# Matmuls without a reader beside the first maximum units

### What is the reference?

```python
q = split_heads(_tlin(x, w_q, s_q, b_q))          # k and v alike
scores = jnp.einsum('bhqd,bhkd->bhqk', q, k) / jnp.sqrt(jnp.float32(HEAD))
attn = jax.nn.softmax(scores, axis=-1)
ctx = jnp.einsum('bhqk,bhkd->bhqd', attn, v)
...
x = _layernorm(x + _L0_attn_ref(x, ...))
logits = xt @ Wr + br
pr, idx = jax.lax.top_k(logits, 2)
w = jax.nn.softmax(pr, axis=-1)
for e in range(8):
    h = silu(xt @ W1[e] + b1[e]) * (xt @ W2[e] + b2[e])
    y = y + (h @ W3[e] + b3[e]) * cw[:, e:e + 1]
x = _layernorm(x + y)
```

### What was edited?

One unread matmul is issued after each of the first six maximum units of block 0, two after each of the other 26, and two after each of the eight units of block 1 that run alone: 6 + 52 + 16 = 74 in all. They have the shape of a maximum unit (72 rows, 128 columns of weights, 512 columns moving), write `score[0]` and `score[1]`, wait for nothing and signal nothing. The wait for the last copy out of the `score` banks (`qk_kept`) moves ahead of the first unit.

```diff
+            def keep_running(n):
+                for extra in range(1 if n < 6 else 2):
+                    nc.tensor.matmul(score[extra][:, 0, :], q_rows[0][0:ROWS, 0:P], k_rows[0][0:ROWS, 0, 0:HALF],
+                                     start=True, stop=True)
...
             pe.wait_ge(rows_ready[0], ROWS_DMAS * 16)
+            pe.wait_ge(s["qk_kept"], len(CHUNKS))
             for i in range(MAX_BLOCKS):
                 max_block(0, 0, i)
+                keep_running(i)
             max_T(0)
             pe.wait_ge(rows_ready[1], ROWS_DMAS * 16)
             for i in range(AHEAD_FIRST):
                 max_block(1, 1, i)
-            pe.wait_ge(s["qk_kept"], len(CHUNKS))
+                keep_running(MAX_BLOCKS + i)
```

### Where does the old version spend its time?

How to read it: one execution, slowest core, us unless ns; L and a number is a source line. 1 busy time by engine, 2 the same in 40 slices (tenths; PEclk the granted TensorE clock), 3 DMA queues, 4 the chain that set the end, 5 groups by cost and what they waited for, 6 DMA issues and landing times.

```text
span 1123.4 us, 20424 instructions
## 1 busy us (share of the span) xinstructions
PE 1056.5 (94%) x6383; PEld 454.1 (40%) x6383; DVE 903.5 (80%) x2465; ACT 681.7 (61%) x1018; POOL 378.0 (34%) x781
## 2 busy tenths in 40 slices
PE   8799999999999999999999999999999999999980
PEld 4112222222223222222223222222222799999980
DVE  4867888888888888888888888888885677776656
ACT  5025666666666666666666666666668755555544
POOL 7412231222323222222333222222233455553333
PEclk9659999999999999999999999999999999999995
DMA  6511251114213311112211111112103444454426
GB/s 188 161 28 52 70 136 33 38 39 129 50 40 92 83 38 38 38 38 54 52 39 40 40 38 38 38 39 42 33 6 87 160 155 158 158 174 163 165 98 224
DMA packets 56932, 92.37 MB, mean 82 GB/s; under 512 B 12422, under 2 KB 33542, under 8 KB 54518
## 3 DMA queue, kind: packets, MB, share of 16 engines
q1 hardware_dynamic: 50524, 80.68, 25.9%
q0 software_dynamic: 4720, 9.99, 2.7%
q10 hardware_dynamic: 1584, 0.41, 0.2%
HBM read 48.68 MB, written 18.37 MB: 60 GB/s over the span
## 4 chain that ended last, share of the span: by engine, by line
PE 82%; DVE 10%; issue 2%; SPq 2%; DMA 2%; ACT 1%; POOL 1%; ACTq 0%; DVEq 0%; POOLq 0%
PE block_ps L402 25%; PE acc L427 22%; PE score L416 17%; PE score L563 9%; DVE block_max L755 7%; PE acc L573 2%; PE block_ps L573 2%; PE misc L435 1%; SPq L373 1%; DMA bias_q<-in_b_q 1%; PE misc L444 1%; DVE stats L1072 1%; PE score L470 1%; SPq L375 1%; PE block_ps L555 1%
## 5 line engine op out<-in xcount | busy, mean ns | idle before, releaser
L755 DVE TENSOR_REDUCE block_max<-block_ps 128x1 f32<-128x512 f32 x1024 | 664.9, 682 | 110.0 <-PE block_ps L402 105.4
L675 ACT ACTIVATE probs<-score 128x1024 f32<-128x1024 f32 x512 | 500.1, 1022 | 271.4 <-PE score L416 271.3
L427 PE MATMUL acc<-probs,v_grp 128*9 128x512 f32 x2048 | 271.1, 602 | 0.0
L402 PE MATMUL block_ps<-k_mem,q_mem 72*128 72x512 bf16 x512 | 201.6, 410 | 13.3 <-DVE block_max L755 6.2
L402 PE MATMUL block_ps<-spare,q_mem 72*128 72x512 bf16 x512 | 188.9, 385 | 8.1 <-DVE block_max L755 2.2
L416 PE MATMUL score<-q_mem,k_mem 75*128 75x512 bf16 x512 | 157.3, 389 | 0.0
L416 PE MATMUL score<-q_mem,spare 75*128 75x512 bf16 x512 | 151.5, 379 | 0.3 <-ACT probs L675 0.2
L402 PEld LDWEIGHTS block_ps<-k_mem,q_mem 72*128 72x128 bf16 x512 | 48.0, 100 | 221.4 <-DVE block_max L755 205.5
L402 PEld LDWEIGHTS block_ps<-spare,q_mem 72*128 72x128 bf16 x512 | 47.1, 98 | 208.5 <-DVE block_max L755 203.5
L563 PE MATMUL score<-xT_s,k_mem 128*128 128x128 f32 x952 | 119.7, 277 | 2.9 <-issue 2.8
L563 PEld LDWEIGHTS score<-xT_s,k_mem 128*128 128x128 f32 x952 | 111.9, 192 | 5.5 <-issue 4.6
(11 more groups left out here) (168 smaller groups left out, 996.4 us busy)
## 6 DMA issues: line engine op xcount, KB each, us to landing
k_mem<-wb SPq DMA_DIRECT2D x48, 324.0 KB
q_mem<-q_dram SPq DMA_DIRECT2D x32, 288.0 KB
k_mem<-k_dram SPq DMA_DIRECT2D x48, 192.0 KB
spare<-k_dram SPq DMA_DIRECT2D x48, 192.0 KB
x_s<-x_disp SPq DMA_DIRECT2D x71, 65.0 KB
spare<-y_disp SPq DMA_DIRECT2D x8, 512.0 KB, 6.7
q_mem<-wb SPq DMA_DIRECT2D x12, 324.0 KB
x_all<-wb SPq DMA_DIRECT2D x11, 324.0 KB
```

What stands on the lines that cost most here:

```text
L402: nc.tensor.matmul(block_ps[n][:, :], q_rows[slot][0:ROWS, q:q + P], k_rows[slot][0:ROWS, h, n * HALF:(n + 1) * HALF], start=True, stop=Tr ...
L427: ins = nc.tensor.matmul(acc[32 * h:32 * h + VW, :], v_grp[slot][:, kt, h, :], probs[:, kt % 2, h, :], start=(kt == 0), stop=(kt == KT - 1 ...
L675: nc.scalar.activation(probs[:, kt % 2, 2 * pr:2 * pr + 2, :], score[pr][:, :, :], ACT.Exp, scale=SCALE).then_inc(exp_done[pr], 1)
L755: nc.vector.tensor_reduce(block_max[:, odd, i % 2, i // 2:i // 2 + 1], block_ps[i % 2][:, :], AX.X, ALU.max).then_inc(s["max_done"], 1)
```

### What were the times without the change?

| what | value |
|---|---|
| executions | 1118.74, 1123.98, 1128.10 us |
| the profiled execution, its own time | 1125.07 us |
| its span in the profile | 1123.4 us |
| TensorE busy, share of the span | 1056.5 us, 94% |
| VectorE busy, share of the span | 903.5 us, 80% |
| 32 reductions of block 0, alone | 31.44 to 53.24 us |
| eight units of block 1, alone | 54.86 to 60.98 us |
| granted clock, 40.0 to 44.0 us | 0.50 |
| granted clock, 84.5 to 88.9 us | 0.50 |
| granted clock, 88.9 to 94.3 us | 0.99 |

### Faster or slower?

New time over old: 1.0207, so slower.

The kernel after takes 1147.76 us, the median of four executions (1142.75 to 1148.89), against 1123.7 us for the kernel before (four executions, 1118.74 to 1128.1). The ratio is 1.0207 with a 95% interval of 1.0155 to 1.0259: slower by about 24 us. The profiled execution took 1147.52 us, with a span of 1145.9 us.

What follows compares the result with a forecast made beforehand. The prediction took the matmul-to-VectorE-reduction loop to bound the units and TensorE at half clock block 0's steps. About 10 us from steps plus 1 to 1.5 from units gave 1124 - 11 = 1113 us, range 1109 to 1129.

Steps and rivals of the forecast that it cites:

- What bounds the stretch: From 31 to 53 us the matmul-to-reduction loop bounds, VectorE busy 3.69 of 4 us; in block 0's steps TensorE bounds.
- That the clock holds: With added matmuls beside the units, TensorE keeps the full clock into block 0, whose steps take 3.8 instead of 6.4 us.
- the added work fits beside a reduction: At the units, three matmuls take 0.65 us at full clock, below the 0.68 us of an average first-block reduction.
- That the clock goes with density: About 34 us, just after matmuls become sparse, TensorE's clock falls from 1.00 to 0.50 and stays there into the loop.
- The sum, if the clock holds: Whole kernel: about 10 us from block 0's steps and 1 to 1.5 us from the units, 1124 - 11 = 1113 us.
- The 10 us from the steps: About four block 0 steps at full clock: three save 2.5 us each, a part step 2.3, the opening step 0.4.
- 1 to 1.5 us: Gain over 40 units from a pace of 0.65 us in place of 0.68 to 0.70 us.
- The other side: The clock falls despite the added matmuls and block 0 stays slow: 1128 us or some 1140 us; slower by over 1%: 0.18.
- The rival: Clock falls among the first units, three matmuls taking 1.28 us: some 1140 us; chance of over 1% slower 0.18.
- The milder case: Clock falls in the 2.12 us wait before the transpose; eight units behind take 1.28 instead of 0.70 us: 1128 us.
- The moved wait: Moving the wait ahead of the first unit costs nothing, because ScalarE's last copy ends before that unit starts.

### Why was the prediction wrong?

The main cause of the slowdown: the clock was already lost when the unread matmuls began to pile up, and they could not bring it back, so each of them cost 0.43 us on the engine that now set the pace. TensorE waited 1.93 us for the rows of the first unit (a unit is one matmul and the VectorE reduction that frees its bank), its granted clock went from 1.00 to 0.50 (2.4 to 1.2 GHz) about 2 us behind that wait, and a unit with two unread matmuls took 1.28 us in place of 0.70. The 32 units of the first block lost 15.2 us, the eight units of the second block that run alone 4.6 us, and the steps behind them 2.4 us more because the clock came back at 114 us and not at 89 us. Filling that wait with ten more unread matmuls and the one ahead of the transpose of the maxima with eight, with nothing else altered, brought the ratio to the kernel before from 1.0207 to 0.9934 (1147.8 and 1111.9 us, on different chips); going down to one unread matmul per unit gave 0.85 us per unit, a ratio of 1.0057 and 1129.1 us.

- **What bounds the stretch.** It was said that the loop from matmul to reduction bounds the units before the change, and TensorE the first steps behind them. Right: VectorE was busy 3.69 of 4 us there, and with both waits filled and the clock held, the steps of the first block up to the next transpose took 21.55 us in place of 32.95.
- **That the clock holds.** The forecast rests on this, and it is the step that failed: the clock went to 0.50 at 32.2 us and stayed there until 114 us. The waits were in the profile before the change, 2.12 us ahead of the transpose and 1.41 us ahead of the first unit:

```profile
31.03 0.59 PE L402 MATMUL block_ps<-k_mem,q_mem 72*128 72x512 bf16 x2 [1.41 <-DVE v_last L736]
```

The prediction only worked out that the added work fits beside a reduction, and laid a fall above all to the second wait; the first one, ahead of any added work, it did not name as a cause. In the kernel before, the sparse units were enough by themselves: with the first wait filled and no unread matmul beside the units the clock fell all the same, 4.4 us after the first unit, and the time stayed (1120.1 us, ratio 1.0006).
- **That the clock goes with density.** The prediction read from the profile that the clock falls just after the matmuls have become sparse, and the added matmuls were to make them dense. Dense matmuls alone were not enough: behind the fall TensorE was busy without a break from 34 to 64 us with 72-row matmuls, and the clock stayed at 0.50. The same number of unread matmuls on all 128 rows brought the clock back at 35.0 us, within the first units, and the time to 1112.3 us; their operands held other values too, and rows and values were not separated. The Trainium skill (TensorE: Matmul & The Clock Gate, Part 1) says that "the default state is throttled, and activity releases the throttle"; these traces agree only for some activity. The row of the profile before that hinted at it was a step of the first block: 6.04 of 6.40 us busy at 0.50, four steps long. The traces also show what ran when the clock rose: in all five in which it was still low behind the units, a group of eight weighing matmuls on 128 rows was just ending, here in the kernel after, where it rose at 114.1 us.

```profile
112.43 1.86 PE L433 MATMUL acc<-probs,v_grp 128*9 128x512 f32 x8
```

In three of the five, such groups had ended before without a rise, ten in all, so this fits the row count but does not prove it.
- **The sum, if the clock holds.** Three matmuls in 0.65 us fit beside a reduction: right, 0.65 to 0.66 us was measured wherever the clock was 1.00. The 10 us from the steps were 11.4 us in the run with both waits filled; where 1 to 1.5 us were expected from all 40 units, 1.35 us came from the first 32 and 0.54 us from the eight behind them. The saving reached the end: from one profiled execution to the other the span fell by 13.3 us. Against the kernel before on the same chip that run gained 8.2 us in the medians (1111.92 against 1120.15 us) where 11 were forecast. The forecast was worked out from one profiled execution of 1125 us; other executions of the same kernel had mean granted clocks up to 0.971 in place of 0.963 and took as little as 1113 us, so less was to be had in them; where these kept the clock was not traced.
- **The other side.** The rival, that the clock falls and three matmuls take 1.28 us, was the right mechanism with the right pace, but it was given 0.18 and too small a time, some 1140 us. 26 units at 0.58 us, six at about 0.15 and eight at 0.58 make 20.6 us from its own numbers, and the later return of the clock adds 2.4. The milder case, a fall only in the wait ahead of the transpose, was given 1128 us. With the first wait alone filled just that happened in the profiled execution, and the median was 1120.4 us (ratio 1.0028).
- **The moved wait** cost nothing, as said: ScalarE's last copy ended at 27.3 us, and the first unit waited for a transfer until 30.16 us.

### What carries over to other kernels?

Matmuls that only keep TensorE busy are a bet on the clock at the moment they start: list every wait of TensorE of a microsecond or two in the stretch, ahead of the first added matmul too. With filler on 72 rows, all of them had to be filled: one of two gave nothing (ratio 1.0028), both gave 0.9934. If the clock is lost anyway, the filler costs double and may sit on the path, so work it out at the lower clock before it is put in. Filler on all 128 rows (here with other values as well) was the safer choice: it brought the clock back with neither wait filled, for a ratio of 0.9944. Read from the profile not only where the clock falls but what ran just before it rose.

### What did the runs show of the hardware?

- Keeping the clock and getting it back are different things. 72-row matmuls held 1.00 from 31 us into the first block when both waits were filled, and stayed at 0.50 for over 30 us, busy without a break, when the clock was lost early. With as many unread matmuls on 128 rows (and other values) the clock came back twice in one execution, lost at 31.5 and back at 35.0 us, lost at 55.5 and back at 58.9 us.
- Waits of 1.68 and 1.93 us between dense stretches were enough to lose the clock; with both filled it stayed at 1.00. Sparse units lost it without such a wait, 4.4 us after the first of them. The Trainium skill (TensorE: Matmul & The Clock Gate, Part 1) gives back-to-back starts of 426.7 ns and 215.7 ns for 512 columns at the two levels; the traces agree, with 0.43 and 0.22 us.
- The kernel before varies by 1.5% from execution to execution (1112.96 to 1129.53 us in one set of 25), with the mean granted clock going from 0.971 to 0.956 alongside. With both waits filled four executions lay within 1.5 us of each other.
